# Graph attention layer on one core: work of VectorE, ScalarE and TensorE handed to GpSimd, and a new tail

### What is the reference?

```
Wh = h @ W                                   # 4096 x 64
e = (Wh @ a1)[:, None] + (Wh @ a2)[None, :]  # 4096 x 4096
e = leaky_relu(e, negative_slope=0.2)
scores = where(adj > 0, e, -9e15)            # adj: 4096 x 4096 int32
attention = softmax(scores, axis=1)
h_prime = attention @ Wh
y = layernorm(x + elu(h_prime), axis=-1)     # x: 4096 x 64, all f32
```

### What was edited?

Eight things are done.

- The epilogue of the first block's two parts (divide, max, min, adds) is done on GpSimd in place of VectorE; VectorE keeps the turns and the row sums.
- Of the first block's nine scaled copies that are added, the four with even number are made by GpSimd, in quarters; which loads are summed so changes (SUMMED).
- For eight loads of the second block (SHARED) GpSimd makes the last quarter of `probs` itself, in three operations; ScalarE and VectorE make the other three quarters, and TensorE waits for both.
- For four loads of the second block (LATE_SUMMED) the DEN product is left out in the same way as in the first block, with ScalarE's copies and GpSimd's adds, and a closing product after load 55.
- xt comes in one transfer, and so does the first load; the first mask's first half is made after exp_rows(0).
- TensorE's second row of idle turns is 6 long, not 3.
- The middle part's steps are placed earlier by up to one load.
- The tail is one part of eight tiles, turned as one, with the other steps in halves; its mean is no longer scaled by itself, but in the step that subtracts it.

```diff
-PARTS = ((0, 0, 8), (0, 8, 8), (1, 0, 8), (1, 8, 4), (1, 12, 4))
-TAIL = (3, 4)
+PARTS = ((0, 0, 8), (0, 8, 8), (1, 0, 8), (1, 8, 8))
+EARLY_PARTS = (0, 1)
+MIDDLE = 2
+TAIL = 3
+HALVES = (slice(0, 4), slice(4, 8))
 TURN_AT = (34, 35, C_FROM + 1)
-DIVIDE_AT = (36, 37, C_FROM + 2)
-ADD_H_AT = (38, 40, C_FROM + 3)
-EXP_AT = (40, 41, C_FROM + 6)
-ADD_EXP_AT = (39, 41, C_FROM + 4)
-AVERAGE_AT = (41, 43, C_FROM + 5)
-SQUARE_AT = (46, 48, TOTAL - 1)
-SUM_SQ_AT = (45, 47, TOTAL - 1)
+EXTEND_AT = (34, 35)
+DIVIDE_AT = (36, 37)
+EXP_AT = (40, 41)
+RELU_AT = (38, 40)
+ADD_EXP_AT = (42, 43)
+AVERAGE_AT = (45, 47, C_FROM + 4)
+CENTRE_AT = (46, 48)
+SQUARE_AT = (51, 53, TOTAL - 1)
+SUM_SQ_AT = (50, 52, C_FROM + 6)
+SCALE_AT = (52, 54)
 WH_AT = (1, 4)
 TURN_WH_AT = (3, 6)
@@ -67,7 +73,14 @@
 R_AT = (15, 18, 21, 24)
 R_MOVE_AT = 38
 EARLY_AT = C_FROM + 2
-SUMMED = (5, 7, 9, 11, 13, 15, 17, 19, 21, 23)
+SUMMED = (3, 6, 8, 11, 13, 16, 18, 21, 23, 26)
+CLOSE_AT = A_LOADS - 2
+LATE_SUMMED = (43, 46, 49, 52)
+CLOSE_LATE_AT = B_FROM - 1
+SHARED = (39, 41, 44, 47, 50, 51, 53, 54)
...
             sp.dma_start(weights_s[:, :], weights_in).then_inc(w_landed, 16)
-            for w in range(2):
-                cols = slice(w * HALF, (w + 1) * HALF)
-                sp.dma_start(xt_s[:, cols], xt[:, cols]).then_inc(xt_landed[w], 16)
-            sp.dma_start(ring[:, 0, 0:HALF], adj[0, 0, :, 0:HALF]).then_inc(adj_landed[0], 16)
-            sp.dma_start(ring[:, 0, HALF:BLOCK], adj[0, 0, :, HALF:BLOCK]).then_inc(rest_landed, 16)
+            sp.dma_start(xt_s[:, :], xt).then_inc(xt_landed, 16)
+            sp.dma_start(ring[:, 0, :], adj[0, 0]).then_inc(adj_landed[0], 16)
...
+            def divide(p):
+                pool.wait_ge(dve_steps[p], TURN_HIGH)
+                pool.tensor_tensor(h_s[p][:, :, :], h_s[p][:, :, :], over_cols(rden[p][:, :]), ALU.mult)\
+                    .then_inc(pool_steps[p], 1)
+
+            def add_h(p):
+                pool.wait_ge(pool_steps[p], P_H)
+                pool.wait_ge(act_steps[p], EXP_H)
+                pool.tensor_scalar(flat(h_s[p][:, :, :]), flat(h_s[p][:, :, :]), 0.0, 0.0, ALU.max, ALU.add)\
+                    .then_inc(pool_steps[p], 1)
+                pool.wait_ge(pool_steps[p], P_RELU)
+                pool.tensor_tensor(flat(xe_s[p][:, :, :]), flat(xe_s[p][:, :, :]), flat(h_s[p][:, :, :]), ALU.add)\
+                    .then_inc(pool_steps[p], 1)
+
+            def add_exp(p):
+                pool.tensor_scalar(flat(exp_s[p][:, :, :]), flat(exp_s[p][:, :, :]), 1.0, 0.0, ALU.min, ALU.add)\
+                    .then_inc(pool_steps[p], 1)
+                pool.wait_ge(pool_steps[p], P_CAP)
+                pool.tensor_tensor(flat(xe_s[p][:, :, :]), flat(xe_s[p][:, :, :]), flat(exp_s[p][:, :, :]), ALU.add)\
+                    .then_inc(pool_steps[p], 1)
+
...
+            def scale_probs(k):
+
+                n = SUMMED[k]
+                pool.wait_ge(probs_ready, n + 1)
+                pool.wait_ge(den_added, QUARTERS * max(k - 2, 0))
                 for c in range(QUARTERS):
                     cols = slice(c * BANK, (c + 1) * BANK)
+                    pool.tensor_scalar(scaled[:, k % 2, cols], probs[:, n % PROBS, cols], v[:, n, D:D + 1], 0.0,
+                                       ALU.mult, ALU.add).then_inc(pool_scaled, 1)
+
+            def add_scaled(k):
+
+                if k % 2:
+                    pool.wait_ge(act_scaled, k // 2 + 2)
+                for c in range(QUARTERS):
+                    cols = slice(c * BANK, (c + 1) * BANK)
+                    if k % 2 == 0:
+                        pool.wait_ge(pool_scaled, QUARTERS * (k // 2 - 1) + c + 1)
                     if k > 1:
                         pool.wait_ge(den_added, QUARTERS * (k - 2) + c + 1)
                     pool.tensor_tensor(den_sum[:, cols], den_sum[:, cols], scaled[:, k % 2, cols], ALU.add)\
                         .then_inc(den_added, 1)
+
+            def add_late(k):
+
+                done = len(SUMMED) - 1 + k - 1
+                pool.wait_ge(act_scaled, len(SUMMED) // 2 + 1 + k + 1)
+                for c in range(QUARTERS):
+                    cols = slice(c * BANK, (c + 1) * BANK)
+                    if k > 1:
+                        pool.wait_ge(den_added, QUARTERS * (done - 1) + c + 1)
+                    pool.tensor_tensor(den_sum[:, cols], den_sum[:, cols], scaled[:, k % 2, cols], ALU.add)\
+                        .then_inc(den_added, 1)
+
+            def share(k):
+                n = SHARED[k]
+                if k:
+                    pool.wait_ge(own_probs_ready, k)
+                pool.wait_ge(r_kept, QUARTERS)
+                pool.tensor_scalar(own[:, 0, :], r_late[:, own_cols], 1.0, q[:, tile_of(n):tile_of(n) + 1],
+                                   ALU.min, ALU.max).then_inc(capped_ready, 1)
+                pool.wait_ge(adj_landed[n % RING], landed(n))
+                pool.tensor_scalar(own[:, 1, :], ring[:, n % RING, own_cols], 1.0, 0.0, ALU.min, ALU.max)\
+                    .then_inc(edges_ready, 1)
+                pool.wait_ge(capped_ready, k + 1)
+                pool.wait_ge(edges_ready, k + 1)
+                pool.wait_ge(probs_used, n - PROBS + 1)
+                if n - PROBS in LATE_SUMMED:
+                    pool.wait_ge(act_scaled, len(SUMMED) // 2 + 1 + LATE_SUMMED.index(n - PROBS) + 1)
+                pool.tensor_tensor(probs[:, n % PROBS, own_cols], own[:, 0, :], own[:, 1, :], ALU.mult)\
+                    .then_inc(own_probs_ready, 1)
 
...
             for k in range(1, len(SUMMED)):
+                if k % 2 == 0:
+                    scale_probs(k)
                 add_scaled(k)
             pool.wait_ge(edgeless_ready, 1)
             pool.wait_ge(xn_landed, 16)
-            extend_x(0)
-            extend_x(1)
-            centre(0)
-            centre(1)
-            scale(0)
-            scale(1)
-            extend_x(2)
-            centre(2)
+            for n in range(A_LOADS, C_FROM):
+                if n in SHARED:
+                    share(SHARED.index(n))
+                if n - 2 in LATE_SUMMED[1:]:
+                    add_late(LATE_SUMMED.index(n - 2))
+                for p in EARLY_PARTS:
+                    if n == EXTEND_AT[p]:
+                        extend_x(p)
+                    if n == DIVIDE_AT[p]:
+                        divide(p)
+                    if n == RELU_AT[p]:
+                        add_h(p)
+                    if n == ADD_EXP_AT[p]:
+                        add_exp(p)
+                    if n == CENTRE_AT[p]:
+                        centre(p)
+                    if n == SCALE_AT[p]:
+                        scale(p)
+            extend_x(MIDDLE)
+            centre(MIDDLE)
+            scale(MIDDLE)
             pool.wait_ge(y_stored[0], 16)
-            for p in TAIL:
-                extend_x(p)
-            scale(2)
+            for g in range(2):
+                extend_tail(g)
...
-                act.activation(held(mask[:, n % MASKS, :], n), held(ring[:, n % RING, :], n), ACT.Relu)\
-                   .then_inc(mask_ready, 1)
+                if n in SHARED:
+                    cols = slice(0, BLOCK - BANK)
+                    act.activation(mask[:, n % MASKS, cols], ring[:, n % RING, cols], ACT.Relu).then_inc(mask_ready, 1)
+                else:
+                    act.activation(held(mask[:, n % MASKS, :], n), held(ring[:, n % RING, :], n), ACT.Relu)\
+                       .then_inc(mask_ready, 1)
...
-            make_first_mask(0)
             act.wait_ge(biases_ready, 2)
             exp_rows(0)
             act.activation(q[:, :], gt[:, :, SQUARE // 2], ACT.Exp, bias=bias_q[:, :], scale=1 - SLOPE)\
                .then_inc(q_ready, 1)
+            make_first_mask(0)
             exp_rows(1)
             act.activation(v[:, :, D], gt[:, :, SQUARE // 2], ACT.Exp, bias=bias_w[:, :], scale=SLOPE)\
                .then_inc(w_ready, 1)
             make_first_mask(1)
             for n in range(1, TOTAL):
                 make_mask(n)
-                if n - MASKS + 1 in SUMMED:
-                    scale_probs(SUMMED.index(n - MASKS + 1))
+                behind = n - MASKS + 1
+                if behind in SUMMED:
+                    k = SUMMED.index(behind)
+                    if k == 0:
+                        scale_probs(behind, den_sum[:, :], 0)
+                    if k == 1:
+                        act.wait_ge(x_sum_ready, 1)
+                    if k % 2:
+                        scale_probs(behind, scaled[:, k % 2, :], k - 2)
+                if behind in LATE_SUMMED:
+                    k = LATE_SUMMED.index(behind)
+                    if k == 0:
+                        act.wait_ge(den_closed, 1)
+                        scale_probs(behind, den_sum[:, :], 0)
+                    else:
+                        scale_probs(behind, scaled[:, k % 2, :], len(SUMMED) - 1 + max(k - 2, 0))
...
+                if n in SHARED:
```

(151 more changed lines are left out.)

97 lines of the change are left out of this document (51 added, 46 removed).

### What does the profiler show before the change?

One profiled execution on the slowest core, in us unless ns is written; L12 is line 12 of the kernel. 1 busy time (PEld: TensorE's weight loads), 2 busy tenths in 40 slices (PEclk: granted clock), 3 DMA queues, 4 the chain that ended last, 5 costly groups with the idle time before them and its releaser, 6 DMA issues.

```text
span 211.9 us, 4193 instructions
## 1 busy us (share of the span) xinstructions
PE 187.8 (89%) x1764; PEld 61.5 (29%) x1764; DVE 185.4 (88%) x175; ACT 156.0 (74%) x116; POOL 77.3 (37%) x66
## 2 busy tenths in 40 slices
PE   8798999968899899999999979989999999999600
PEld 7133232212222222222223212222223225564200
DVE  2159999688989988779999999999999997999994
ACT  2059875999999999999993796777778565861142
POOL 3002003049997989891007800211530000060480
PEclk9999999999999999999999999999999999999985
DMA  5999999999999999999999999999867778700002
GB/s 172 349 426 428 418 421 418 421 422 424 413 422 421 415 422 421 416 421 421 419 422 419 421 422 422 416 422 418 306 199 268 226 237 283 265 3 2 0 0 99
DMA packets 17971, 70.65 MB, mean 333 GB/s; under 512 B 1312, under 2 KB 9888, under 8 KB 10784
## 3 DMA queue, kind: packets, MB, share of 16 engines
q1 hardware_dynamic: 17952, 70.39, 83.6%
HBM read 69.34 MB, written 1.05 MB: 332 GB/s over the span
## 4 chain that ended last, share of the span: by engine, by line
PE 32%; ACT 22%; DVE 19%; issue 12%; DMA 12%; POOL 2%; SPq 0%; DVEq 0%; ACTq 0%
PE ps L698 29%; ACT mask L361 12%; DVE probs L471 9%; DMA ring<-in_adj 8%; ACT scaled L396 5%; DMA xt_s<-in_xt 3%; POOL den_sum L324 2%; DVE h_s L517 1%; DVE xe_s L523 1%; DVE xe_s L529 1%; ACT scaled L424 1%; PE ps L669 1%; DVE row_sum L534 1%; PE ps L677 1%; DVE h_s L512 1%
## 5 line engine op out<-in xcount | busy, mean ns | idle before, releaser
L698 PE MATMUL ps<-probs,v 128*32 128x512 f32 (+1 forms) x1648 | 163.7, 545 | 10.1 <-DVE probs L471 9.3
L361 ACT ACTIVATE mask<-ring 128x2048 bf16<-128x2048 int32 (+1 forms) x71 | 119.5, 1712 | 23.5 <-DVE probs L471 18.1
L471 DVE SCALAR_TENSOR_TENSOR probs<-ps,q,mask 128x2048 f32<-128x2048 f32 (+1 forms) x57 | 122.5, 2193 | 11.1 <-ACT mask L361 9.4
L698 PEld LDWEIGHTS ps<-probs,v 128*32 128x32 f32 x1648 | 50.1, 110 | 121.4 <-issue 74.8
L324 POOL TENSOR_TENSOR den_sum<-den_sum,scaled 128x512 f32<-128x512 f32 x36 | 45.1, 1286 | 13.8 <-ACT scaled L396 13.8
L471 DVE SCALAR_TENSOR_TENSOR probs<-r_late,q,mask 128x1024 f32<-128x1024 f32 (+1 forms) x14 | 25.1, 1808 | 0.0
L297 POOL TENSOR_TENSOR xe_s<-edgeless,iso 128x512 f32<-128x512 f32 (+1 forms) x5 | 4.4, 871 | 49.4 <-DVE den L501 49.3
L396 ACT ACTIVATE scaled<-probs,v 128x2048 f32<-128x2048 f32 x9 | 17.9, 1990 | 0.0
L291 POOL TENSOR_TENSOR v<-v 128x768 f32<-128x768 f32 (+1 forms) x2 | 3.4, 1722 | 31.4 <-DVE v L478 17.8
L306 POOL TENSOR_TENSOR h_s<-xe_s,mean 128x512 f32<-128x512 f32 x3 | 4.5, 1507 | 25.9 <-DVE mean L536 25.9
L300 POOL TENSOR_TENSOR xe_s<-xe_s,xn_s 128x512 f32<-128x512 f32 (+1 forms) x5 | 10.1, 2019 | 0.4
(11 more groups left out here) (76 smaller groups left out, 69.5 us busy)
## 6 DMA issues: line engine op xcount, KB each, us to landing
ring<-in_adj SPq DMA_DIRECT2D x55, 1024.0 KB, 12.8
ring<-in_adj SPq DMA_DIRECT2D x18, 512.0 KB, 5.4
xt_s<-in_xt SPq DMA_DIRECT2D x2, 512.0 KB, 5.6
xn_s<-in_xn SPq DMA_DIRECT2D x1, 1024.0 KB, 23.5
out<-h_s SPq DMA_DIRECT2D x3, 256.0 KB, 5.5
out<-h_s SPq DMA_DIRECT2D x2, 128.0 KB, 2.0
weights_s<-in_weights SPq DMA_DIRECT2D x1, 129.0 KB, 2.1
```

Of the source, the lines that this page charges most:

```text
L361: act.activation(held(mask[:, n % MASKS, :], n), held(ring[:, n % RING, :], n), ACT.Relu)\
L471: dve.scalar_tensor_tensor(out=held(probs[:, n % PROBS, :], n), in0=r_now.rearrange("p (c n) -> p c n", c=QUARTERS)[:, :, cols_of(n)], sca ...
L698: mm = pe.matmul(ps[quarter(c), SUM_BANKS[sums_at(n)][part], cols_of(n)], v[:, jt, part * SQUARE:(part + 1) * SQUARE], probs[:, n % PROBS, ...
```

### What were the times without the change?

| what | value |
|---|---|
| median of 3 runs | 212.87 us (212.59 to 213.7) |
| the profiled execution's own time | 213.72 us |
| its span | 211.9 us |
| TensorE matmul busy | 187.8 us (89%) |
| VectorE busy | 185.4 us (88%) |
| ScalarE busy | 156.0 us (74%) |
| GpSimd busy | 77.3 us (37%) |
| DMA moved | 70.65 MB, mean 333 GB/s |

### What was predicted before the run?

ScalarE was taken to pace the first block, TensorE the second, VectorE the last half loads. Gains of 3 + 2 + 1.5 + 0.5 = 7 us, less 1 us for stalls, from 212.87 gave 207.0 us, range 202.5 to 213.5.

### Faster or slower?

Run time went up by 2.4%.

The changed kernel takes 218.28 us (median of 4 runs, 216.82 to 219.08) against 213.0 us for the kernel before: a ratio of 1.0237, with a 95% interval of 1.0175 to 1.0298. It is slower by 2.4%, beyond the noise; 207.0 us was forecast. The four runs took 219.08, 218.47, 216.82 and 218.08 us, with a mean granted clock of 0.956, 0.955, 0.977 and 0.961; the profile is of the first, the longest of them.

What follows compares the result with a forecast made beforehand.

Steps and rivals of the forecast that it cites:

- stalls on GpSimd: Whole kernel: 1 us taken off the summed gain of 7 us for waits on GpSimd.
- about 70 us in a stretch of 74 us: Second block, 112 to 186 us: GpSimd's shares, late adds and early epilogue, at 1.24 us an operation.
- strongest way to a slower kernel: GpSimd falls behind, densest around loads 50 to 54; TensorE waits, 9 us of stalls, ending at 216 us.
- slower: Whole kernel: the outcome of a longer time than before, given a chance of 0.16.
- late sums: Second block: four row sums taken off TensorE save 2.9 us, closing costs 0.86 us, net 2 us.
- a lighter VectorE: Second block, 112 to 186 us: 1.5 us of TensorE's idle time counted back.
- 0.091 us a record: Second block: TensorE's time per record in its 46.39 us without a gap, beside the late sums' saving.
- The first block: ScalarE sets the pace at 75 to 112 us; relieving it returns 3 us of TensorE's 5.6 us idle time.
- The start: Start of the kernel: the same work in another order, counted as nothing.
- The last half loads: VectorE is the limit there, 13.83 us busy of 14, and little is removed from it.
- The tail: End of the kernel: one small step is lost, for 0.5 us.

### Why was the prediction wrong?

The main cause of the slowdown is that eight loads of the second block have a quarter of their weights made by GpSimd, which made three of these quarters too late: TensorE waited 8.6 us for those quarters (2.6, 1.2 and 4.8 us) and then ran some 4.2 us longer on matmuls at a lower granted clock (0.50 to 0.84 in the stretches behind two of the waits). With these shares alone taken out, and all else of the change left in, the kernel took 208.28 us: 10.0 us less than the changed kernel's 218.28, and 2.5% less than the kernel before (interval 2.1% to 3.0%). Waits and clock come to 12.8 us, more than the 10.0 us, since without the shares 2.1 us of waits for VectorE remain in the same stretch, and the profile is of the longest of four runs.

- **The step that failed.** The forecast's sum took 1 us for stalls on GpSimd; measured were 8.6 us and the lower clock behind them. The size of GpSimd's work was right, partly by luck: about 70 us in a stretch of 74 us was written, from 56 operations at a mean of 1.24 us, and the trace has operations of 67.7 us in the 69 us from 111 to 180 us. The 24 operations of the shares took 20.6 us where 1.24 us each makes 29.8, and the operations of the epilogue were longer than that mean by about as much. What was wrong was to read 70 of 74 us as nearly fitting. An engine that runs one queue in order, with TensorE waiting for single results out of it, needs each result in time, and some of its inputs come late (with the epilogue on VectorE GpSimd stood still for 8 us until VectorE's mean came). The prediction's own strongest way to a slower kernel, 9 us of stalls around loads 50 to 54 and 216 us, is close to what happened: 8.6 us of waits, the longest for load 53. But only that one, 4.8 us, lies where it was looked for; the other 3.8 us are at loads 39 and 44, behind the epilogue's operations on GpSimd. It left out the clock, and all of "slower" had been given a chance of 0.16.
- **Two things make the shares late, and each is enough.** They show in four kernels. With the epilogue of the first block's parts back on VectorE, GpSimd had idle time before 143 us but the kernel still took 219.08 us: the three late adds of 5.0 us, with shares and scalings between them, fill the 30 us from 147 to 177 us, in which TensorE has about ten loads, and TensorE waited 5.9 us for the share of load 53. With the shares moved to earlier loads and the epilogue on GpSimd it took 218.8 us: GpSimd had worked without a break since 111 us and was late for the shares of loads 39, 44 and 50, by 9.1 us of waits in all. Only both together, 213.15 us, helped, by 5.9 us against the epilogue put back alone, and one share behind an add still made a wait of 3.4 us. The last add itself held nothing up: in all four kernels TensorE's closing product started 2 us or more after it had ended.
- **The first wait has a further part, read from the traces and not tested alone.** The share of load 39 ended 3.9 us after VectorE's part of that load. Just before it GpSimd and VectorE had slowed each other: two adds of x took 3.21 us each where the same add took 2.15 us later, and the first of two divides took 3.09 us where the second took 1.04 us. That is 4.2 us of GpSimd's time, which no count of operations at a mean shows.
- **The second block without the shares: the sum right, its parts less so.** Forecast was 3.5 us less: 2 us by the late sums (four loads whose row sum GpSimd adds up in place of TensorE), 1.5 us of idle time given back by a lighter VectorE. Without the shares the block took 75.7 us where the kernel before took 79.35, 3.6 us less. The late sums gave more than forecast, an estimated 2.6 us: 32 records at 0.108 us less 0.86 us for closing the sum. The 0.091 us a record of the prediction is a mean over full loads and half loads (the latter 264 records in 14.43 us, 0.055 each). Of the idle time little came back: the waits of over 0.4 us are 2.1 us in both traces, and VectorE was busy 27.90 of 28 us from 112 to 140 us where it had been busy 27.86. The rest, about 1 us, is in holes too short to be listed: 120 records from 123.89 us on took 14.23 us in the kernel before, 0.119 us each. The other side: with the late sums back on TensorE and the shares kept, the kernel took 213.52 us, since GpSimd was spared 15.1 us of adds (and ScalarE four copies of 2.0 us) and the wait of 4.8 us was gone.
- **The first block: 3 us forecast, 0.8 us measured.** TensorE's closing product for the row sums of the first block came 2.3 us earlier, and 1.5 us of that is the start (below). ScalarE was relieved, 33.74 us busy of 37 instead of 36.70, but TensorE idled 1.9 us there instead of 1.4. It was wrong to take relief of the busiest engine for idle time given back. TensorE waited for VectorE's weights as long as before, 5.6 us from 29 to 112 us. VectorE's waits for masks fell from 9.2 to 4.8 us, but it waited a new 4.3 us for GpSimd's copies, because it may not overwrite weights that GpSimd has yet to read. Where the 0.8 us come from stays open. The waits from 29 to 112 us (total, times, longest) of the kernel before, then of the changed one:

```profile
PE ps L698 <- DVE probs L471: 5.6, 11, 1.2
DVE probs L471 <- ACT mask L361: 9.2, 9, 2.1
...
PE ps L883 <- DVE probs L626: 5.6, 6, 1.6
DVE probs L626 <- ACT mask L487: 4.8, 5, 2.2
DVE probs L626 <- POOL scaled L390: 4.3, 3, 1.5
```

- **The start: 0 forecast, 1.5 us gained.** The first load's first matmul began at 17.54 us instead of 19.07. The second half of xt had been waited for until 8.80 us; as one transfer it is all there for the products that begin at 6.85 us. That this is due to the transfer and not to the other edits of the start was read from the traces and not tested alone.
- **The last half loads: 0 forecast, 1.0 us lost.** VectorE takes the middle part's sum of squares one half load earlier, before weights that TensorE waits for: the longest wait of TensorE there is 1.25 us where it was 0.52 us. Without the shares this stretch is as long, 15.15 us, so they are not the cause; that it is the earlier sum of squares was read from the traces, not tested alone.
- **The tail: 0.5 us forecast, 0.2 us measured.** The small step that scaled the mean, 0.94 us in the kernel before, is gone, but the tail's xe_s (x, to which the result is added) now comes from GpSimd 0.7 us late, twice.

### What carries over to other kernels?

Before work is handed to an idle engine, list its queue in program order over the stretch in question, with the time by which each result is wanted and the earliest time at which each input is there; a sum of busy times that just fits is a warning. An operation that the limiting engine waits for should not stand behind a 5 us block that nobody wants at once, and it is worth asking which part of the change to leave out: without the shares, the rest of this one was a gain of 2.5%. When the engine that waits is TensorE, count the lower clock behind the wait too.

### What did the runs show of the hardware?

- A GpSimd tensor_scalar over 128x512 f32 with two fixed scalars took 1.93 us with min and add and 0.62 us with min and max on the same tile (exp_s of the epilogue). On h_s of the epilogue it took 1.93 us with max and add and with max and max alike. Mult and add with a scalar per partition took 0.71 us on a third tile. Why the pairs differ was not settled.
- GpSimd and VectorE slow each other where VectorE reads both inputs from SBUF. Of two weights out of r_late (5.68 us together) the first took 2.38 us, beside GpSimd's add of x, and the second 3.38 us, beside that add and the divide; alone they took 2.34 us. The add took 3.21 us and the divide 3.09 us; in the last half loads, with less running beside it, the add took 2.15 us, and the next divide, with VectorE on weights out of PSUM, 1.04 us. Weights out of PSUM took 2.33 to 2.35 us beside a GpSimd that was never idle, as they had before (2.345 us). The Trainium skill (GPSIMD Engine Reference, "8. Key points") names the case of two SBUF inputs; the trace agrees.
- For the late adds, order and not contention was the trouble: GpSimd's adds took 1.286 us each at 147 to 177 us and 1.290 in the first block. Ahead of the first share contention had its part, as said above.
